# A two-layer attention, FFN and slot-mixture kernel: all loads on one queue, warm-up in pieces, steps in another order

## The edit

The three weights and the bias that ScalarE issued move to SyncE, as steps of the list. `packed` (identity, context, positions, masks, gammas, b1) is now the first transfer. The warm-up matmuls come in pieces of 4: five pieces ahead of the first key projection, one after the first fuse piece. `bias` moves to the head of VectorE's list and gets a wait for `packed`. All the rest of `ORDER` is arranged anew.

```diff
-WARM_UP = 12
+WARM_UP = 4
...
 ORDER = """
-keys_out stats.A.0 warm keys rstd.A.0 aggr.A.0 normed.A.0 xT_out.A.0 fuse.0.0 rstd.A.1 stats.A.1 values_out ld_b2 aggr.A.1
-rstd.A.2 heads_k_out normed.A.1 stats.A.2 heads_v_out scores_max.0 values aggr.A.2 xT.A.0 heads_v_lo heads_k scores_out.0
-ld_x.0 fuse.0.1 heads_v scores.0 bias rstd.A.3 xT_out.A.1 ld_pack stats.A.3 softmax.0 xT.A.1 fuse.0.2 ld_w.0.0 xT.Z.0
...
+bias keys_out ld_pack warm.0 warm.1 warm.2 warm.3 warm.4 keys stats.A.0 aggr.A.0 rstd.A.0 values_out rstd.A.1 ld_k0 values
+fuse.0.0 normed.A.0 heads_k_out warm.5 xT_out.A.0 stats.A.1 aggr.A.1 heads_k heads_v_lo heads_v_out fuse.0.1 xT.A.0 heads_v
+rstd.A.2 scores_max.0 ld_v0 normed.A.1 stats.A.2 scores.0 fuse.0.2 xT.A.1 scores_out.0 xT.Z.0 fuse.0.3 scores.1 probsT.0
...
+            def load_k0():
+                sp.dma_start(wk0s[:, :], wk0).then_inc(in_k0, 16)
...
+            def load_bo():
+                sp.dma_start(bo_s[:, :], bo.to_broadcast([P, D])).then_inc(in_bo, 16)
...
-            for dst, src, there in ((wk0s, wk0, in_k0), (wv0s, wv0, in_v0), (wo0s, wo0, in_o0)):
-                act.dma_start(dst[:, :], src).then_inc(there, 16)
-            act.dma_start(bo_s[:, :], bo.to_broadcast([P, D])).then_inc(in_bo, 16)
...
             def bias():
+                dve.wait_ge(in_pack, 16)
                 dve.wait_ge(consts, 5)
...
-            def warm():
+            def warm(turn):
-                pe_.wait_ge(consts, 1)
+                if turn == 0:
+                    pe_.wait_ge(consts, 1)
                 for _ in range(WARM_UP):
                     mm(bank[7][:, 0:P], ones[:, :], ones[:, :], start=True, stop=True, skip_group_check=True)
```

More of the change, by code:

```diff
@@ L50 @@
 ORDER = """
-keys_out stats.A.0 warm keys rstd.A.0 aggr.A.0 normed.A.0 xT_out.A.0 fuse.0.0 rstd.A.1 stats.A.1 values_out ld_b2 aggr.A.1
-rstd.A.2 heads_k_out normed.A.1 stats.A.2 heads_v_out scores_max.0 values aggr.A.2 xT.A.0 heads_v_lo heads_k scores_out.0
-ld_x.0 fuse.0.1 heads_v scores.0 bias rstd.A.3 xT_out.A.1 ld_pack stats.A.3 softmax.0 xT.A.1 fuse.0.2 ld_w.0.0 xT.Z.0
-softmax_sum.0 ld_q0 xT_out.Z.0 scores.1 softmax_rec.0 squares.0 ld_w.0.1 fuse.0.3 probsT.0 normed.A.2 softmax_out.0 l1_keys
@@ L55 @@
[L55 to L82, removed]
@@ L83 @@
-ld_w.2.3 expert.3.2 expert.3.3 finish ld_w.2.0 combine.2 combine.3 ld_w.3.1
+bias keys_out ld_pack warm.0 warm.1 warm.2 warm.3 warm.4 keys stats.A.0 aggr.A.0 rstd.A.0 values_out rstd.A.1 ld_k0 values
+fuse.0.0 normed.A.0 heads_k_out warm.5 xT_out.A.0 stats.A.1 aggr.A.1 heads_k heads_v_lo heads_v_out fuse.0.1 xT.A.0 heads_v
+rstd.A.2 scores_max.0 ld_v0 normed.A.1 stats.A.2 scores.0 fuse.0.2 xT.A.1 scores_out.0 xT.Z.0 fuse.0.3 scores.1 probsT.0
+xT.A.2 rstd.A.3 aggr.A.2 xT_out.A.1 softmax_sum.0 softmax_rec.0 softmax.0 softmax_out.0 normed.A.2 csplit.0 scores_max.1
@@ new lines @@
+rstd.B.0 l1_keys scores_out.1 xT_out.Z.0 fuse.1.0 xT_out.A.2 probsT_out.0 attend.0 scores.2 l1_keys_out l1_values fuse.1.1
+softmax_sum.1 softmax.1 stats.A.3 aggr.A.3 ld_w.0.0 probsT.1 se_scale squares.0 fuse.1.2 ld_q0 squares.1 ld_x.0 attend_out.0
+attend.1 softmax_rec.1 xT.A.3 softmax_out.1 scores_max.2 stats.B.0 xT.Z.1 rstd.B.1 aggr.B.0 ld_w.0.1 probsT_out.1 ld_o0
+normed.A.3 normed.B.0 ld_bo l1_values_out xT.B.0 xT_out.A.3 scores_out.2 xT_out.Z.1 fuse.1.3 xT_out.B.0 ffn.0 softmax.2
+softmax_sum.2 attend_out.1 csplit.1 se.0 probsT.2 scores.3 fuse.2.0 attend.2 rstd.C.0 softmax_rec.2 softmax_out.2 wqo_lo
@@ new lines @@
+stats.B.1 se_out.0 fuse.2.1 ffn_out.0 se.1 scores_max.3 probsT_out.2 aggr.B.1 scores_out.3 xT.B.1 stats.C.0 softmax_sum.3
+aggr.C.0 fuse.2.2 normed.B.1 ffn.1 attend_out.2 wqo softmax.3 softmax_rec.3 ld_x.1 fuse.2.3 xT.C.0 xT_out.B.1 probsT.3 xT.Z.2
+ld_x.2 normed.C.0 se_out.1 rstd.B.2 ffn_out.1 stats.B.2 softmax_out.3 se.2 stats.C.1 fuse.3.0 aggr.B.2 aggr.C.1 attend.3
+csplit.2 probsT_out.3 normed.B.2 query.0 xT_out.C.0 xT.B.2 xT.C.1 fuse.3.1 se.3 xT_out.Z.2 ffn.2 sig.0.0 query.1 xT.Z.3
+sig.0.1 se_out.2 fuse.3.2 normed.C.1 xT_out.B.2 fuse.3.3 attend_out.3 val.0.0 query_out.0 se_out.3 rstd.C.1 xT_out.C.1
@@ new lines @@
+val.0.1 sig.1.0 xT.C.2 ffn_out.2 stats.B.3 sig_out.0.0 xT.B.3 stats.C.2 aggr.B.3 sig_out.0.1 xT_out.Z.3 sig_out.0.2 proj.0
+aggr.C.2 normed.C.2 rstd.C.2 normed.B.3 query.2 query_out.1 sig.1.1 sig_out.0.3 ffn.3 val_out.0.1 xT_out.C.2 ld_w.0.2
+sig_out.1.0 proj_out.0 val.1.0 val.1.1 xT_out.B.3 csplit.3 sig_out.1.1 sig.2.0 stats.D.0 query_out.2 sig_out.1.2 ld_b2 proj.1
+aggr.D.0 ffn_out.3 xT.C.3 stats.C.3 aggr.C.3 rstd.B.3 rstd.D.0 sig_out.1.3 val_out.1.1 sig_out.2.0 normed.C.3 rstd.C.3 xT.D.0
+sig.2.1 normed.D.0 proj_out.1 query.3 sig_out.2.1 rstd.D.1 val.2.0 xT_out.C.3 sig_out.2.2 sig_out.2.3 stats.D.1 val.2.1
@@ new lines @@
+ld_w.0.3 normed_out.D.0 aggr.D.1 sig.3.0 proj.2 query_out.3 val_out.2.1 normed.D.1 xT_out.D.0 proj_out.2 stats.D.2 ld_w.1.1
+sig.3.1 sig_out.3.0 xT.D.1 ld_kv1 sig_out.3.1 rstd.D.2 sig_out.3.2 sig_out.3.3 aggr.D.2 normed_out.D.1 val.3.0 val.3.1
+ld_w.1.0 L_part.0.0 val_out.3.1 xT_out.D.1 normed_out.D.2 normed.D.2 proj_out.3 stats.D.3 proj.3 aggr.D.3 L_part.1.0 rstd.D.3
+xT_out.D.2 ld_slot ld_x.3 normed.D.3 xT.D.2 xT_out.D.3 ld_w.1.2 w2.0 normed_out.D.3 L_part.0.1 L_out.0 L_out.1 L_part.2.0
+xT.D.3 L_part.1.1 ld_w.3.1 L_part.0.2 L_out.2 L_part.0.3 T_out.0 T_out.1 L_part.1.2 L_part.2.1 L_out.3 L_out.4 L_part.2.2
@@ new lines @@
+L_out.5 ld_w.1.3 T_out.2 L_part.1.3 L_part.2.3 T.0 L.3 T.1 T_out.3 L.4 L.5 L_out.6 w1.0 T.2 S.0 T_out.4 w2.1 T.3 L.6 ld_w.2.0
+T_out.5 T.4 T.5 w2.2 S_out.0 S.1 L.7 T.6 w1.1 S.2 w1.2 w1.3 hidden.0.0 ld_w.2.3 S_out.1 L_out.7 w2.3 hidden.0.1
+hidden_out.0.0 hidden_out.0.1 ld_qo T.7 hidden.0.2 S_out.2 T_out.6 own_sum hidden_out.0.2 hidden_out.0.3 hidden.0.3
+hidden.1.0 hidden.1.1 expert.0.0 own_top hidden_out.1.0 expert.0.1 hidden_out.1.1 expert.0.2 hidden.1.2 expert.0.3 ld_w.2.1
+hidden_out.1.2 expert_out.0.3 own_topT hidden.1.3 hidden.2.0 spread own_topT_out expert.1.0 T_out.7 hidden_out.1.3
@@ new lines @@
+hidden_out.2.0 expert.1.1 ld_w.3.0 expert.1.2 expert.1.3 hidden.2.1 spread_out.0 spread_out.1 ld_w.2.2 S.3 hidden_out.2.1
+own_split.0 S_out.3 ld_w.3.2 hidden.2.2 hidden_out.2.2 hidden.2.3 hidden.3.0 ld_w.3.3 expert_out.1.3 own_split.1 expert.2.0
+hidden_out.2.3 combine.0 expert.2.1 expert.2.2 expert.2.3 own_sumT hidden.3.1 own_sumT_out expert_out.2.3 hidden.3.2
+expert.3.0 hidden_out.3.0 expert.3.1 hidden.3.3 hidden_out.3.1 expert.3.2 combine.1 hidden_out.3.2 hidden_out.3.3
+expert_out.3.3 expert.3.3 combine.2 finish combine.3
@@ L329, in load_pack, with load_v0, load_o0 @@
                 sp.dma_start(pack[:, :], packed).then_inc(in_pack, 16)
+            def load_k0():
+                sp.dma_start(wk0s[:, :], wk0).then_inc(in_k0, 16)
+            def load_v0():
+                sp.dma_start(wv0s[:, :], wv0).then_inc(in_v0, 16)
+            def load_o0():
+                sp.dma_start(wo0s[:, :], wo0).then_inc(in_o0, 16)
+            def load_bo():
+                sp.dma_start(bo_s[:, :], bo.to_broadcast([P, D])).then_inc(in_bo, 16)
             def load_q0():
@@ L345, in load_slot @@
                 sp.dma_start(slot_s[:, :], slot).then_inc(in_slot, 16)
-            steps = {"ld_pack": load_pack, "ld_q0": load_q0, "ld_x": load_x, "ld_w": load_w, "ld_b2": load_b2, "ld_kv1": load_kv1, "ld_qo": load_qo, "ld_slot": load_slot}
+            steps = {"ld_pack": load_pack, "ld_k0": load_k0, "ld_v0": load_v0, "ld_o0": load_o0, "ld_bo": load_bo, "ld_q0": load_q0, "ld_x": load_x, "ld_w": load_w, "ld_b2": load_b2, "ld_kv1": load_kv1, "ld_qo": load_qo, "ld_slot": load_slot}
             for name, *which in STEPS:
```

## The program it belongs to

```python
# x: (2, 1024, 256) f32, ctx: (2, 64, 256) f32
x = x + L0_xattn(layernorm(x), ctx)   # 8 heads of 64, queries and keys in 4 windows, softmax, @ Wo + bo
x = x + L0_ffn(layernorm(x))          # 8 groups of 256 tokens, each with its own W1, b1, W2, b2, no activation between
x = x + L1_xattn(layernorm(x), ctx)   # 16 heads of 16, sigmoid scores
xn = rms_norm(layernorm(x)) * gamma_x
se = rms_norm(slot_embeds) * gamma_slot           # 8 experts x 128 slots
logits = xn @ se.T                                # per batch 1024 x 1024
slots = softmax(logits, over experts).T @ xn
processed = gelu(slots @ w1) @ w2
x = x + softmax(logits, over all slots) @ processed
```

## Where the time went without the edit

| What | Before |
|---|---|
| time, median of 3 (lowest to highest) | 230.4 us (228.86 to 231.8) |
| the profiled execution: its time, its span | 230.08 us, 228.2 us |
| spans of the 8 cores | 224.5 to 228.2 us |
| TensorE (PE) busy | 211.6 us, 93% of the span |
| TensorE weight load (PEld) busy | 191.7 us, 84% |
| VectorE (DVE) busy | 126.5 us, 55% |
| ScalarE (ACT) busy | 99.1 us, 43% |
| GpSimd (POOL) busy | 42.7 us, 19% |
| chain that ended last, by engine | PE 83%, DMA 5%, DVE 5%, ACT 3% |
| read from HBM | 16.23 MB |

### Profiler output for the unedited kernel

One profiled execution on the slowest core, in us unless ns is written; L12 is line 12 of the kernel. 1 busy time (PEld: TensorE's weight loads), 2 busy tenths in 40 slices (PEclk: granted clock), 3 DMA queues, 4 the chain that ended last, 5 costly groups with the idle time before them and its releaser, 6 DMA issues.

```text
span 228.2 us, 4062 instructions; the slowest of 8 cores (224.5 to 228.2 us)
## 1 busy us (share of the span) xinstructions
PE 211.6 (93%) x1640; PEld 191.7 (84%) x1640; DVE 126.5 (55%) x270; ACT 99.1 (43%) x173; POOL 42.7 (19%) x55
## 2 busy tenths in 40 slices
PE   8049999999999999989979999999999999999994
PEld 8048878889987797977678969999999999999994
DVE  0030586957787534778563455438774794471502
ACT  2000334533454333446526779977464175343200
POOL 4010132392430003033530020122000007100000
PEclk9755999999999999999997999999999999999999
DMA  6999933998000000050040000000000000000001
GB/s 193 201 274 331 336 134 111 256 306 342 5 0 0 3 0 4 0 187 0 0 169 17 0 0 3 0 0 4 0 0 3 0 3 0 0 4 0 3 0 46
DMA packets 4772, 16.74 MB, mean 73 GB/s; under 512 B 529, under 2 KB 913, under 8 KB 4370
## 3 DMA queue, kind: packets, MB, share of 16 engines
q1 hardware_dynamic: 4178, 14.79, 20.4%
q10 hardware_dynamic: 576, 1.70, 2.8%
HBM read 16.23 MB, written 0.26 MB: 72 GB/s over the span
## 4 chain that ended last, share of the span: by engine, by line
PE 83%; DMA 5%; DVE 5%; ACT 3%; issue 1%; POOL 1%; SPq 0%; DVEq 0%; POOLq 0%
PE psum L285 18%; PE psum L287 17%; PE psum L286 17%; PE psum L995 13%; DMA pack<-in_packed 5%; PE psum L858 3%; PE psum L884 3%; PE psum L1042 2%; PE psum L1108 2%; PE psum L872 2%; PE psum L1058 1%; ACT ef L530 1%; DVE o_lo L594 1%; PE psum L911 1%; PE psum L953 1%
## 5 line engine op out<-in xcount | busy, mean ns | idle before, releaser
L995 PE MATMUL psum<-w12r 128*128 128x256 f32 x128 | 32.3, 399 | 0.0
L995 PEld LDWEIGHTS psum<-w12r 128*128 128x128 f32 x128 | 24.3, 199 | 3.5 <-issue 0.4
L560 ACT ACTIVATE hf<-psum 128x512 f32<-128x512 f32 x16 | 9.5, 596 | 23.4 <-PE psum L287 20.3
L285 PE MATMUL psum<-w_lo,h_hi 128*128 128x256 f32 x64 | 18.4, 287 | 0.0
L604 DVE BATCH_NORM_STATS2 small<-xs 128x6 f32<-128x256 f32 x32 | 11.9, 415 | 11.6 <-DMA xs<-in_x 11.3
L285 PE MATMUL psum<-e_lo,xn_hi 128*128 128x256 f32 x64 | 18.3, 287 | 0.0
L285 PE MATMUL psum<-slT_lo,w_hi 128*128 128x256 f32 x64 | 18.2, 284 | 0.0
L287 PE MATMUL psum<-slT_hi,w_hi 128*128 128x256 f32 x64 | 18.1, 283 | 0.0
L286 PE MATMUL psum<-e_hi,xn_lo 128*128 128x256 f32 x64 | 18.1, 283 | 0.0
L286 PE MATMUL psum<-slT_hi,w_lo 128*128 128x256 f32 x64 | 18.1, 283 | 0.0
L287 PE MATMUL psum<-w_hi,h_hi 128*128 128x256 f32 x64 | 18.1, 283 | 0.0
(11 more groups left out here) (202 smaller groups left out, 599.1 us busy)
## 6 DMA issues: line engine op xcount, KB each, us to landing
w12r<-in_fw SPq DMA_DIRECT2D x16, 512.0 KB, 13.9
w_f<-in_w SPq DMA_DIRECT2D x2, 1024.0 KB, 5.7
xs<-in_x SPq DMA_DIRECT2D x4, 256.0 KB, 13.7
slot_s<-in_slot SPq DMA_DIRECT2D x1, 1024.0 KB, 18.5
wk0s<-in_wk ACTq DMA_DIRECT2D x1, 512.0 KB, 3.4
wv0s<-in_wv ACTq DMA_DIRECT2D x1, 512.0 KB, 5.7
wo0s<-in_wo ACTq DMA_DIRECT2D x1, 512.0 KB, 8.0
wq0s<-in_wq0T SPq DMA_DIRECT2D x1, 512.0 KB, 12.9
```

The source lines that it names most:

```text
L285: nc.tensor.matmul(outp, lhs[0], rhs[1], start=start, stop=False, skip_group_check=True)
L560: a_.activation(hf[j % 2][:, :], bank[4 + j % 2], ACT.Gelu).then_inc(g_act, 1)
L995: last = mm(bank[5][:, m * D:(m + 1) * D], w12r[g % WBUFS][:, w1c + m * P:w1c + (m + 1) * P], w12r[g % WBUFS][:, w2c:w2c + D], start=c == ...
```

## A guess before measuring

Bound first by an arrival, then by TensorE: about 10 us won at TensorE's start, 7 to 9 us of it passed on as loads end sooner, late steps give or take 1 to 2 us; 222.0 us, from 217.5 to 228.0.

## Timing with the edit

Faster: a run takes 3.8% less time than it did.

The changed kernel took 222.12 us (median of 4 runs, 220.08 to 222.18) against 230.42 us before: a ratio of 0.962, with a 95% interval from 0.954 to 0.970. The profiled execution took 220.08 us, with a span of 218.3 us on the slowest core; the eight spans lie between 216.4 and 218.3 us.

What follows compares the result with a forecast made beforehand.

Steps and rivals of the forecast that it cites:

- the transfer of `packed` holds the start; put first, it lets TensorE begin 6 to 8 us earlier: Kernel start: `packed` and `wk0` first, there at 6.5 to 7.5 us; key projection 6 to 8 us earlier.
- the clock gives back another 3.5 us: Key projection and first fuse piece: if TensorE stays busy enough to hold its clock, they give back 3.5 us.
- the loads end 7 to 9 us sooner, and that is what is passed on: Weight loads in the first ten slices: without waits they end 7 to 9 us sooner; that, not 10 us, is passed on.
- the order of the late steps gives or takes 1 to 2 us: Late steps, TensorE nearly always busy: their new order should give or take 1 to 2 us.
- the single queue might be the slower one: Loads: one queue stays at 197 GB/s, 14.2 MB last until 72 us, time about 244 us; slower overall had 0.05.

Runs made afterwards that it cites:

- the kernel with four steps moved: Changed kernel with the old step order except `hcT`, `stats.A.3`, `squares.0` and `values` moved, new loads and warm-ups kept; 226.08 us, ratio 0.984 to the kernel before.

## Looking back

### Why the prediction was right, and where its reasons were wrong

The time was forecast as 222.0 us and came out as 222.1 us. Two of its steps held, one named only half of the cause, and one was wrong. That the times agree to 0.1 us is luck.

**The main cause.** On the slowest core TensorE starts its work 7.2 us earlier (first key projection at 7.61 instead of 14.78 us) with its clock up, and the lead reaches the end because the new step order fits the new order of the loads: behind the start, TensorE waits only 0.3 us for VectorE and 1.1 us for a weight in its first 80 us. Neither half does anything alone. With the new loads and the old steps the kernel took 231.1 us; with the new steps and the old loads 231.2 us; with both, 222.1 us.

**Predicted: the transfer of `packed` holds the start; put first, it lets TensorE begin 6 to 8 us earlier.** The size was right (7.2 us), the cause half of it. The first key projection needs `hcT`, the sum of context and positions, which VectorE makes from `packed`. Before, VectorE made it behind two gates: the statistics of the first tokens (`stats.A.0`), which waited for these tokens until 11.3 us, and `packed` at 14.4 us. The chain and the list of waits before name only the gate that opens last. With `packed` made the first transfer and nothing else changed, it was early, the statistics now waited until 13.4 us, and the time stayed at 229.8 us. With one exchange undone in the changed kernel (`stats.A.0` again ahead of `hcT`), `packed` was there at 4.1 us, `hcT` ran at 15.0 us, and the time was 232.0 us. The step that failed is the reading of one releaser as the only one; the exchange of the two steps stands in the diff of the list, and the prediction gives it no part. The Trainium skill, page "TensorE: Matmul & The Clock Gate", section "Architectural detail: the array is 16× 32×32, not 1× 128×128", says that VectorE and ScalarE take their instructions strictly in order; the trace agrees, with those 11 us between the operand and the instruction.

**Predicted: the clock gives back another 3.5 us.** For the three pieces of work at the start this held. Keys, first FFN piece and values took from 14.78 to 23.85 us before, 9.1 us, most of it at a granted clock of about 0.5, and from 7.61 to 13.05 us after, 5.4 us at 1.00. The lead grew by only 2.7 us, from 7.2 to 9.9 us at the product of V and Wo, since the last piece of warm-ups, which the sum left out, takes TensorE from 13.05 to 14.04 us. With 12 warm-ups instead of 24 TensorE idled 2.0 us ahead of the keys and the clock fell on some cores; the time was 223.0 us, not clearly apart from 222.1 us, so that run does not show what the clock at the start is worth in the time.

**Predicted: the loads end 7 to 9 us sooner, and that is what is passed on.** This is the step that was wrong, though its number came out. The loads did end about 8 us sooner (near 49 instead of 57 us), but that does not set the time: with the new loads, the old steps and `hcT` moved ahead, they ended near 50 us as well, and the kernel took 228.8 us. In the changed kernel the slowest core waits for a weight just once, 1.1 us for the third FFN piece at 23.2 us, and with it the lead there goes from 9.9 to 8.2 us (25.59 against 33.78 us at the next product). Core 4, which waits for no weight, has a lead of 7.8 us over core 0 of before at the product of V and Wo and keeps it. At the last normalisation of stage D the lead is 8.1 us on this pair of cores (107.90 against 115.98 us) and 8.5 us on the two slowest (109.77 against 118.27 us). The forecast fell on the right number since about 10 us less a loss of 1 to 2 us is much the same, whichever mechanism takes the loss; that is the luck in it.

**Predicted: the order of the late steps gives or takes 1 to 2 us.** For the late steps right: 108.6 us before and 108.5 us after from that normalisation to the end, on cores whose clock stays up there. But the sum had no term for the order of the early steps, and that decides whether the start is worth anything. With the new loads, the old steps and only `hcT` ahead, VectorE waited 5.0 us near 30 us for the last tokens, which are now a late load, ahead of a softmax that was ready, TensorE idled 3.0 us and its clock fell: 228.8 us. With that step moved too, 226.7 us. With ScalarE's wait for the slot embeddings and TensorE's for the first FFN piece also taken away, 226.1 us: the waits went, but a wait of 2.1 us for the first tokens stayed, and the clock fell after it on some cores. Which places of the new order bring the last 4 us is not settled; the trace points to the first tokens' transpose, which the new order puts behind two pieces of work that need no tokens: on two cores whose clock stayed up, 3.2 of the 3.5 us between these kernels are lost ahead of the product of V and Wo, 2.0 of them in the wait for the first tokens. Moving that transpose alone was not tried.

**Predicted: the single queue might be the slower one.** This did not come about. Its first slice ran at 166 GB/s against 193 before, but all the bulk slices after it at 227 to 346 GB/s. When only `packed` and `hcT` were brought forward and ScalarE's queue stayed, the first FFN piece landed at 14.7 us on the slowest core, TensorE idled 5.4 us, and the time was 233.1 us; with one queue and 12 more warm-ups that piece was taken at 10.0 us in the same step order. The Trainium skill, page "DMA: Bandwidth & Descriptors", section "Queues, rings and completion order", says that the DMA engines take turns between the queues that have work; the trace agrees: the piece and the loads ahead of it on its own queue are 1.1 MB with two queues and 1.9 MB with one, yet about 3.6 MB had been moved when it was taken with two, and about 2.2 MB with one.

### What to carry to other kernels

A wait in a profile shows the gate that opened last; before a load is moved, look which other instructions stand ahead of the waiting one on its engine and what they wait for. When loads are put in another order, go through every in-order engine's list and move each step that waits for a load behind the work that is ready without it; here half of the change without the other was worth nothing. An earlier start is worth what is left of it after the next wait, so follow the lead from step to step in the two timelines rather than adding up what was removed.

### What the runs showed of the hardware that was not expected

The clock of one core and that of another part ways after the same wait. In the kernel with four steps moved, core 3 and core 5 both idled about 2 us at 14 to 17 us; behind it the granted clock was 0.54 on core 3 (17.1 to 22.8 us) and 1.00 on core 5, and their spans were 223.8 and 219.9 us; 2.5 of these 3.9 us are there at the last normalisation of stage D. In the kernel before, a wait of 1.3 us for the last normalisation is there on both core 0 and core 2; in the 4 us from 119 us on core 0 and from 121 us on core 2 the clocks were:

```profile
119.00:123.00 4.00, 4.00 (x34) 4.00 (x35) 1.66 (x3) 2.25 (x5) 0.00 (x0) 1.00 0.00 0
```

```profile
121.00:125.00 4.00, 3.88 (x20) 3.88 (x21) 1.29 (x2) 1.86 (x4) 0.00 (x0) 0.57 0.00 0
```

In these 4 us core 2 did 20 matmuls and core 0 34, and from that normalisation to the end core 2 took 109.9 us and core 0 108.6 us. So a short wait ahead of dense work can cost more than its own length, and since the slowest of eight cores counts, one core that is hit is enough. Why one core is hit and another is not stays open.
